# Cross-attention and spectral FFN on one core: setup rebuilt on native fp32 products, the first keys placed by copies, the last tiles in a written-out order

## The chip, the cores and the metric

One NeuronCore of one Trainium2 chip runs the whole kernel. The metric is the device time of one execution in microseconds (us), the median of the runs shown. A second number is the span of one profiled execution, from its first to its last instruction.

## The reference, cut to what matters

```python
def _xattn(query, key, value, Wq, bq, Wk, bk, Wv, bv, Wo, bo):   # 16 heads of 32
    q = query @ Wq.T + bq; k = key @ Wk.T + bk; v = value @ Wv.T + bv
    scores = einsum('bqhd,bkhd->bhqk', q, k) / sqrt(32)
    return einsum('bhqk,bkhd->bqhd', softmax(scores), v) @ Wo.T + bo
def _ffn(x, w_freq_real, w_freq_imag, bias):
    w = complex(w_freq_real, w_freq_imag)
    return real(ifft(fft(x) @ w)) + bias
x = x + _xattn(_layernorm(x), ctx_1024, ctx_1024, Wq, bq, Wk, bk, Wv, bv, Wo, bo)
x = x + _ffn(_layernorm(x), w_freq_real, w_freq_imag, bias)
```

x is 8 x 1024 x 512 in fp32, ctx_1024 is 8 x 64 x 512.

## The kernel before

**Tiles and stages.** The 8192 rows of x are 64 tiles of 128 rows. Each tile passes through a pipeline of stages: first layernorm, queries, scores, softmax, values, output projection with residual, second layernorm, the FFN product with residual, store. All products of this pipeline are made of fp16 halves: each operand is scaled by a power of two and split into a high and a low fp16 part, and three of the four products of parts are summed in PSUM (PASSES). High parts are made by ScalarE (ACT), low parts by VectorE (DVE) or GpSimd (POOL). Activations are turned by DMA transposes that SyncE (SP) issues: turn_n1, turn_q, turn_p, turn_o, turn_n2. A wait with no operation behind it shows as a line of its own on SP.

**Order.** Nothing is scheduled at run time. Each engine has its own instruction list. Its function step(b, k), built by staged, runs its stages for different tiles: in step k TensorE (PE) makes scores of tile k-1, queries of k+2, values of k-3, project of k-5 and forward of k-7. DVE's step k is, in this order: stat1 of tile k+7, result k-8, maximum and shift k-1 (row maximum of the scores, subtraction), reciprocals k-3, take_q k+2, take_o k-3, o_rest k-4, residual k-5, moments1, p_rest k-1, stat2 and moments2 k-5. ACT's step k holds first_norm k+5, exponentials and p_high k-1, second_norm k-6 and the high halves. POOL's holds the low halves of n1, q and n2, the two deviations, add_bo (k+2) and add_bias (k-7). Engines are tied by semaphores. steps() writes out steps up to 7, loops over six batches of eight, and writes out the rest, up to step 71, whose stages past tile 63 are left out.

**Setup.** What the pipeline needs first is made between the steps -8 to 7, in an order written by hand in each engine's block:
- Keys and values: PE transposes the context (turn), ACT and DVE split it and the weights into fp32r parts (key_weight_high and _rest, value_weight_high and _rest), and key_products and value_products make 48 fp32r products each (L1044, L1055). ctx is loaded row by row, and one buffer, weight_raw, holds Wk, Wv and Wo in turn.
- The scale of each operand is a power of two from its largest magnitude: own_peak (DVE, L770) reduces 128x2048 elements to one per partition, share_peak (PE, L1096) spreads it over the partitions with the identity, power and gain (DVE, L777 to L785) make the factor.
- keys_high and split_rest split the keys into kv_parts, stack_keys (SP) places them by eight DMAs in key_stack, place_first_keys copies the first batch. Only then can scores(0) run.
- The values are split the same way and spread into value_blocks (spread_high on ACT, L621; spread_rest on DVE, L800).
- The FFN matrix: POOL folds the weights (fold_rows_plus, fold_rows_minus, fold_columns, fold_rest), then spectrum(n) and matrix(n), n = 0 to 3, are products with a table of cosines, L1070 and L1085, in fp32r. Each leaves two halves, which ACT copies (odd) and DVE adds and subtracts (L821, L959). spectrum(2) waits for the sums of spectrum(0). Order before: spectrum 0, 1 after step 1, 2, 3 after step 2, matrix 0, 1 after step 3, 2, 3 after step 4, matrix_gain after step 5, matrix_rest after DVE's step 6.

Of the kernel before, what the change touches and what calls it, by code (L numbers as in the profile page):

```python
# [19 lines left out]
F32 = mybir.dt.float32  # L20
# [13 lines left out]
TOP = 13  # L34
# [32 lines left out]
def xattn_ffn_kernel(nc, x, ctx, Wq, bq, Wk, bk, Wv, bv, Wo, bo, w_halves, w_middle, w_edge, bias, cos_sin, identity, out):  # L67
    B, S, D = x.shape
    KEYS = ctx.shape[1]
# [7 lines left out]
    TILES = B * TPB  # L77
    TG = 2
# [10 lines left out]
    with stack:  # L89
# [21 lines left out]
        peaks = sb("peaks", [P, 3, 8], F32)  # L111
        powers = sb("powers", [P, 8], F32)
        gains = sb("gains", [P, 3, 8], F32)
        factors = sb("factors", [P, 4], F32)
        minus_half = sb("minus_half", [P, 2], F32)
# [23 lines left out]
        sb("first_rows", [P, 4, TG, D], F32, early)  # L139
        ctx_raw = sb("ctx_raw", [P, C, D], F32, early)  # L140
        ahead = sb("ahead", [P, 2, 2, D], F32, early)
        turned = sb("turned", [P, 2, C, D], F32R, early)
        spectra = turned
        weight = sb("weight", [P, 2, C, D], F32R, early)
        weight_raw = sb("weight_raw", [P, C, D], F32, early)
        with nc.sbuf_tensor("plus", [P, 2, 2, D], F32) as plus:
            pass
        fold_low = sb("fold_low", [P, 2, 2, D], F32R, early)
        bv_rows = sb("bv_rows", [P, D], F32, early)
        sb("between", [P, D], F32, early)  # L150
        with nc.sbuf_tensor("mirror", [P, 2, 2, D], F32) as mirror:
            pass
        fold_high = sb("fold_high", [P, 2, 2, D], F32R, early)
        trig = sb("trig", [P, 2, 2, 2, HALF], F32R, early)
        sums = sb("sums", [P, 2, D], F32, early)
        odd = sb("odd", [P, 2, HALF], F32, early)
        early.close()
        folds = ahead[:].rearrange("p s y (n o) -> p s y n o", o=P)
        fold_parts = [whole[:].rearrange("p s y (n o) -> p s y n o", o=P) for whole in (fold_high, fold_low)]
# [24 lines left out]
        ctx_in, wk_in, wv_in, trig_in, ident_in = map(sem, ("ctx_in", "wk_in", "wv_in", "trig_in", "ident_in"))  # L184
        fold_in, middle_in, edge_in, wq_in, wo_in = map(sem, ("fold_in", "middle_in", "edge_in", "wq_in", "wo_in"))
        cols_in, bq_in, bv_in, rows_in = map(sem, ("cols_in", "bq_in", "bv_in", "rows_in"))

        turn_made, key_made, value_made, g_made, a_made = map(sem, ("turn_made", "key_made", "value_made", "g_made", "a_made"))
        turn_hi, turn_lo, key_kept, value_kept = map(sem, ("turn_hi", "turn_lo", "key_kept", "value_kept"))
        wk_hi, wk_lo, wv_hi, wv_lo = map(sem, ("wk_hi", "wk_lo", "wv_hi", "wv_lo"))  # L190
        wq_hi, wq_lo, wo_hi, wo_lo = map(sem, ("wq_hi", "wq_lo", "wo_hi", "wo_lo"))
        trig_hi, trig_lo, plus_made, minus_made, fold_made, cols_hi, cols_lo = map(
            sem, ("trig_hi", "trig_lo", "plus_made", "minus_made", "fold_made", "cols_hi", "cols_lo"))
        g_odd, g_sum, g_hi, g_lo, a_odd, a_sum = map(sem, ("g_odd", "g_sum", "g_hi", "g_lo", "a_odd", "a_sum"))
        peak_own, peak_all = ([sem(f"{name}_{col}") for col in range(7)] for name in ("peak_own", "peak_all"))
        chain, peak_taken = sem("chain"), sem("peak_taken")
        q_gain, k_gain, o_gain, v_gain, a_gain = map(sem, ("q_gain", "k_gain", "o_gain", "v_gain", "a_gain"))
        query_ready = sem("query_ready")
        kv_hi, kv_lo, keys_spread, values_spread = map(sem, ("kv_hi", "kv_lo", "keys_spread", "values_spread"))
# [32 lines left out]
        def steps(eng, step, first):  # L232

            for k in range(first, TPB):
                step(0, k)
            with eng.Fori(1, B - 1) as b:
                for k in range(TPB):
                    step(b, k)
            for k in range(TPB * (B - 1), TILES + STORE):
                step(0, k)  # L240
# [26 lines left out]
        PQ, PB, PK, PV, PO, PA, PBIAS = range(7)  # L267
        SCORES, PROJ, FFN, QUERY = range(4)
        KEY_BANK = (4, 5, 6, 7)
        VALUE_BANK = (4, 5, 6, 7)  # L270
        SPECTRUM_BANK = (1, 2, 1, 2)
        MATRIX_BANK = (2, 3, 2, 3)
        SHARED = (PBIAS, PQ, PK, PO, PV, PA)

        def shared_peaks(col):

            return ps_spare[:, P * (col % 4):P * (col % 4) + P]
# [8 lines left out]
        def _(sp):  # L286
            for done in y_out:
                sp.sem_inc(done, 16)
            weight_rows = "(r p) f -> p r f"

            sp.dma_start(ctx_raw[:], ctx.rearrange("b k f -> (b k) f").rearrange(weight_rows, p=P)).then_inc(ctx_in, 16)
            sp.dma_start(ident[:], identity).then_inc(ident_in, 16)
            sp.dma_start(weight_raw[:], Wk.rearrange(weight_rows, p=P)).then_inc(wk_in, 16)
            sp.dma_start(wq_raw.rearrange("p (c n) -> p c n", c=C), Wq.rearrange(weight_rows, p=P)).then_inc(wq_in, 16)
            sp.dma_start(bq_rows[:], bq.partition_broadcast(P)).then_inc(bq_in, 16)
            sp.dma_start(bk_cols[:], bk).then_inc(cols_in, 16)

            def load_setup():

                sp.dma_start(sums[:].rearrange("p a n -> p (a n)"), cos_sin).then_inc(trig_in, 16)  # L300
# [3 lines left out]
                sp.dma_start(bv_rows[:], bv.partition_broadcast(P)).then_inc(bv_in, 16)  # L304
# [3 lines left out]
            def load_values():  # L308
                sp.wait_ge(wk_hi, 1)
                sp.wait_ge(wk_lo, 1)  # L310
                sp.dma_start(weight_raw[:], Wv.rearrange(weight_rows, p=P)).then_inc(wv_in, 16)
# [91 lines left out]
            for k in range(TPB):  # L403
                step(0, k)
# [835 lines left out]
```

## Time and profile before

| | us |
|---|---|
| median of 3 runs (lowest, highest) | 730.43 (730.19, 730.58) |
| the profiled execution's own time | 728.62 |
| its span | 726.8 |
| PE busy | 651.9 (90%) |
| DVE busy | 622.6 (86%) |
| POOL busy | 592.8 (82%) |
| ACT busy | 423.2 (58%) |
| mean granted clock of TensorE | 0.974 of full |

The profiled execution took 1.8 us less than the median of the runs. Busy shares are means over the span. The page's 40 slices show three stretches: a setup in which PE has between 3 and 8 tenths of a slice, a long even middle at 9 tenths, and a tail of two slices in which every engine falls off. Which stretch a change touches decides which of them counts.

### The profile page before, as it was taken

What the parts mean: (1) busy time and instruction counts of PE and PEld (TensorE: products, weight loads), DVE (VectorE), ACT (ScalarE), POOL (GpSimd) and SP (SyncE); (2) the same over time, 40 slices, a digit from 0 to 9 for tenths busy, and PEclk for the clock granted to TensorE, in tenths of its full rate; (3) what the DMA queues carried; (4) which work ended last, traced back from release to release, by engine and by line L of the source; (5) the groups of instructions that cost most, each with busy time, mean ns of one, the idle gap of its engine ahead of it and who ended that gap; (6) DMA issues with size and microseconds to landing.
All of it is one profiled execution on the core that took longest, in us unless ns stands there. A gap on an engine that the chain in (4) does not pass through costs nothing.

```text
span 726.8 us, 18240 instructions
## 1 busy us (share of the span) xinstructions
PE 651.9 (90%) x6108; PEld 337.9 (46%) x6108; DVE 622.6 (86%) x911; ACT 423.2 (58%) x562; POOL 592.8 (82%) x664
## 2 busy tenths in 40 slices
PE   3884887798999999999999999999999999999885
PEld 2552664344444444444444444444444444454432
DVE  4677889999889999989899998989898889899842
ACT  3535776665665666666666655666656666655510
POOL 3878885998787989899989998899989998974533
PEclk8897899999999999999999999999999999999988
DMA  8682677999999999999999999999999999999962
GB/s 324 228 209 67 111 155 150 176 212 213 204 225 218 226 214 213 213 222 221 221 208 222 218 212 220 214 222 217 221 213 214 214 219 185 204 195 191 192 107 87
DMA packets 418454, 145.26 MB, mean 200 GB/s; under 512 B 405106, under 2 KB 406770, under 8 KB 418164
## 3 DMA queue, kind: packets, MB, share of 16 engines
q1 hardware_dynamic: 418420, 144.83, 95.9%
q8 instruction: 19, 0.31, 0.2%
q14 instruction: 15, 0.12, 0.0%
HBM read 25.77 MB, written 16.78 MB: 59 GB/s over the span
## 4 chain that ended last, share of the span: by engine, by line
SPq 27%; DVE 20%; issue 15%; DMA 12%; PE 11%; POOL 9%; ACT 3%; DVEq 1%; POOLq 0%; ACTq 0%
DMA rows<-in_x_dram 8%; SPq L385 7%; SPq L371 4%; SPq L345 4%; SPq L378 4%; DVE most L893 4%; SPq L339 4%; PE ps_proj L1149 4%; PE ps_ffn L1160 4%; DVE o_parts L755 3%; POOL n_parts L422 3%; PE ps_q L1124 3%; DMA n2T<-n_parts 2%; DVE rows L878 2%; DVE rows L941 1%
## 5 line engine op out<-in xcount | busy, mean ns | idle before, releaser
L1160 PE MATMUL ps_ffn<-ffn,n2T 128*128 128x512 f16 x768 | 178.7, 383 | 25.6 <-DMA n2T<-n_parts 24.0
L1149 PE MATMUL ps_proj<-WoT,oT 128*128 128x512 f16 x768 | 178.8, 383 | 8.8 <-DMA oT<-o_parts 8.7
L1124 PE MATMUL ps_q<-WqT,n1T 128*128 128x512 f16 x768 | 180.0, 385 | 4.9 <-DVE WqT L791 2.9
L422 POOL TENSOR_TENSOR n_parts<-n,n_parts 128x512 f16<-128x512 f32 x128 | 155.7, 1233 | 32.7 <-ACT n_parts L552 32.7
L661 ACT ACTIVATE prob<-shifted,factors 128x1024 f32<-128x1024 f32 x64 | 73.6, 1150 | 177.9 <-DVE shifted L899 177.9
L1160 PEld LDWEIGHTS ps_ffn<-ffn,n2T 128*128 128x128 f16 x768 | 71.1, 98 | 130.9 <-DMA n2T<-n_parts 37.6
L501 POOL TENSOR_TENSOR rows<-rows,bias_rows 128x512 f32 (+1 forms) x64 | 114.9, 1795 | 0.0
L1149 PEld LDWEIGHTS ps_proj<-WoT,oT 128*128 128x128 f16 x768 | 71.1, 98 | 87.6 <-DMA oT<-o_parts 10.1
L1124 PEld LDWEIGHTS ps_q<-WqT,n1T 128*128 128x128 f16 x768 | 70.7, 99 | 86.8 <-issue 6.4
L929 DVE SCALAR_TENSOR_TENSOR prob_parts<-prob,prob_parts 128x1024 f16<-128x1024 f32 x64 | 93.6, 1462 | 5.5 <-ACT prob_parts L667 5.5
L422 POOL TENSOR_TENSOR q_parts<-q_sum,q_parts 128x512 f16<-128x512 f32 x64 | 87.5, 1366 | 0.0
L513 POOL TENSOR_TENSOR rows<-rows,bo_rows 128x512 f32 (+1 forms) x64 | 85.5, 1336 | 0.3
L552 ACT ACTIVATE n_parts<-n 128x512 f16<-128x512 f32 x128 | 79.7, 622 | 2.7
L899 DVE TENSOR_TENSOR shifted<-ps_s,most 128x1024 f32<-128x1024 f32 x64 | 78.4, 1225 | 2.7
L893 DVE TENSOR_REDUCE most<-ps_s 128x16 f32<-128x1024 f32 x64 | 77.7, 1214 | 0.0
L905 DVE BATCH_NORM_STATS2 stats<-rows 128x6 f32 (+1 forms) x64 | 44.2, 691 | 37.9 <-DMA rows<-in_x_dram 34.6
L635 ACT ACTIVATE n<-rows,minus_mean,rstd 128x512 f32 (+1 forms) x64 | 51.6, 806 | 43.0 <-POOL minus_mean L494 43.0
L667 ACT ACTIVATE prob_parts<-prob 128x1024 f16<-128x1024 f32 x64 | 67.6, 1057 | 3.1
L755 DVE TENSOR_TENSOR o_parts<-o_rows,o_parts 128x512 f16<-128x512 f32 x64 | 65.2, 1018 | 0.0
L643 ACT ACTIVATE n<-rows,minus_mean,rstd 128x512 f32 (+1 forms) x64 | 51.2, 800 | 20.9 <-POOL minus_mean L475 20.9
L1137 PEld LDWEIGHTS ps_o<-value_blocks,probT 128*128 128x128 f16 x1536 | 55.0, 97 | 14.8 <-DMA probT<-prob_parts 0.5
L878 DVE SCALAR_TENSOR_TENSOR rows<-ps_ffn,factors,rows 128x512 f32 (+1 forms) x64 | 47.1, 735 | 14.0 <-PE ps_ffn L1160 13.5
(121 smaller groups left out, 783.7 us busy)
## 6 DMA issues: line engine op xcount, KB each, us to landing
rows<-in_x_dram SPq DMA_DIRECT2D x32, 512.0 KB, 4.2
out_dram<-rows SPq DMA_DIRECT2D x32, 512.0 KB, 3.6
ctx_raw<-in_ctx_dram SPq DMA_DIRECT2D x1, 1024.0 KB, 5.2
weight_raw<-in_Wk_dram SPq DMA_DIRECT2D x1, 1024.0 KB, 7.4
ffn<-in_Wq_dram SPq DMA_DIRECT2D x1, 1024.0 KB, 9.6
ahead<-in_w_halves_dram SPq DMA_DIRECT2D x1, 1024.0 KB, 13.4
mirror<-in_w_halves_dram SPq DMA_DIRECT2D x1, 1024.0 KB, 15.4
weight_raw<-in_Wv_dram SPq DMA_DIRECT2D x1, 1024.0 KB, 11.0
```

The lines of the kernel that those rows point to most:

```text
L422: return pool.tensor_tensor(to, whole, high, ALU.subtract)
L501: pool.tensor_tensor(row, row, bias_rows[:], ALU.add).then_inc(x2b_made, 1)
L513: pool.tensor_tensor(row, row, bo_rows[:], ALU.add).then_inc(xb_made, 1)
L552: return act.activation(to, whole, ACT.Copy)
L661: act.activation(prob[:], shifted[:].rearrange("p h n -> p (h n)"), ACT.Exp, scale=factors[:, SCORES:SCORES + 1]).then_inc(p_made, 1)
L755: return dve.tensor_tensor(to, whole, high, ALU.subtract)
L893: dve.tensor_reduce(most[:, t % 2], scores, AX.X, ALU.max).then_inc(s_max, 1)
L899: dve.tensor_tensor(shifted[:], scores, most[:, t % 2].unsqueeze(2).to_broadcast([P, HEADS, KEYS]), ALU.subtract).then_inc(s_shifted, 1)
L929: dve.scalar_tensor_tensor(out=prob_parts[:, t % 2, LOW], in0=prob[:], scalar=2.0 ** P_GAIN, in1=prob_parts[:, t % 2, HIGH], op0=ALU.mult, ...
L1124: last = pe.matmul(ps_q[:], n1T[:, t % 2, left, c], WqT[:, right, c], start=(c == 0 and i == 0), stop=(c == C - 1 and i == 2))
L1149: last = pe.matmul(ps_proj[:], oT[:, t % 2, left, c], WoT[:, right, c], start=(c == 0 and i == 0), stop=(c == C - 1 and i == 2))
L1160: last = pe.matmul(ps_ffn[:], n2T[:, t % 2, left, c], ffn[:, right, c], start=(c == 0 and i == 0), stop=(c == C - 1 and i == 2))
```

## The change

**Setup.** The context comes transposed from the host, Wk and ctx come in quarters (load_keys(c)), and key_products(c) takes one quarter each: 4 products of 128x512 in plain fp32, 16 in all. value_products(r) is 4 such products and a fifth that adds bv from a single row, 20 in all. spectrum and matrix use the fp32 operands directly, 4 products of 256 columns each, 16 per phase. The fp32r splits are gone, with the transposes, take_value and fold_rest, trig_rest, spectrum_rest. In place of own_peak ACT sums magnitudes (total: ACT.Abs with accum_out) for keys, values, Wo and the matrix; Wq and bq keep a maximum on DVE. share sends 2, 4, 1, 4 and 1 columns. Wk, Wv and Wo have buffers of their own. TOP goes from 13 to 14.

**First keys.** first_keys_high and first_keys_rest place the first batch with 4 copies on ACT and 8 on DVE, scores(0) waits for these (first_placed) and stack_keys(h) moves behind steps 1 to 3, split in four.

**Values.** take_value(r), spread_value(r) (ACT) and value_rest(r) (DVE, four 64x256 operations) place one r at a time straight from PSUM.

**Order of the setup.** All four spectrum run after step 3, all four matrix after step 4, matrix_factors and matrix_rest after step 5 on every engine. add_bo moves from tile k+2 to tile k-2 in POOL's step.

**Tail.** The written-out steps end at step 63 (PE: 64), and each engine has a list of its own for the rest. The last two tiles are stored one by one.

```diff
 # the loads, in SP's order
+            load_keys(0)
+            load(0, 0)
+            load_keys(1)
+            load_queries()
+            sp.dma_start(bq_rows[:], bq.partition_broadcast(P)).then_inc(bq_in, 16)
+            load_keys(2)
+            load_keys(3)
+            load(0, 2)
+            turn_n1(0, 0)
+            turn_n1(0, 1)
+            load_values()
+            load(0, 4)
+            load_spectrum()
+            load(0, 6)
+            turn_n1(0, 2)
+            turn_q(0, 0)
+            load_projection()
...
 # PE, setup
+            key_products(0)
+            key_products(1)
+            pe.wait_ge(ident_in, 16)
+            share("query", q_peak, 2)
+            key_products(2)
+            key_products(3)
+            share("key", k_peak, C)
             step(0, -2)
             value_products(0)
+            step(0, -1)
             value_products(1)
+            step(0, 0)
             value_products(2)
+            share("projection", o_peak, 1)
+            step(0, 1)
             value_products(3)
+            share("value", v_peak, C)
             step(0, 2)
             step(0, 3)
+            for n in range(C):
+                spectrum(n)
             step(0, 4)
+            for n in range(C):
+                matrix(n)
             step(0, 5)
+            share("matrix", a_peak, 1)
...
 # ACT, setup
+            step(0, -1)
+            value_total(0)
+            step(0, 0)
+            value_total(1)
+            projection_weight_total()
+            keys_high()
+            value_total(2)
+            projection_weight_high()
+            step(0, 1)
+            value_total(3)
+            take_value(0)
+            spread_value(0)
+            take_value(1)
+            step(0, 2)
+            spread_value(1)
+            take_value(2)
+            spread_value(2)
+            take_value(3)
+            step(0, 3)
+            spread_value(3)
...
 # DVE, setup
             step(0, 0)
+            keys_rest()
+            projection_factors()
+            projection_weight_rest()
             step(0, 1)
+            value_factors()
+            value_rest(0)
+            value_rest(1)
             step(0, 2)
+            value_rest(2)
+            value_rest(3)
             step(0, 3)
+            for n in range(C):
+                spectrum(n)
             step(0, 4)
+            for n in range(C):
+                matrix(n)
             step(0, 5)
+            matrix_factors()
+            matrix_rest()
             step(0, 6)
...
 # SP, tail (T is 63)
+            turn_o(0, T - 3)
+            turn_n2(0, T - 5)
+            turn_p(0, T)
+            turn_o(0, T - 2)
+            store(0, T - 6)
+            turn_o(0, T - 1)
+            turn_n2(0, T - 4)
+            turn_n2(0, T - 3)
+            turn_o(0, T)
...
 # DVE, tail
+            result(0, T - 7)
+            maximum(0, T)
+            shift(0, T)
+            reciprocals(0, T - 2)
+            take_o(0, T - 2)
+            o_rest(0, T - 3)
+            residual(0, T - 4)
+            p_rest(0, T)
+            o_rest(0, T - 2)
+            stat2(0, T - 4)
+            moments2(0, T - 4)
+            for t in range(T - 1, T + 1):
+                result(0, t - 5)
+                reciprocals(0, t)
+                take_o(0, t)
+                o_rest(0, t)
+                after_projection(t - 2)
...
 # PE, tail
+            step(0, TILES)
+            for t in range(T - 1, T + 1):
+                values(0, t)
+                project(0, t - 2)
+                forward(0, t - 4)
+            project(0, T - 1)
+            project(0, T)
+            for t in range(T - 3, T + 1):
+                forward(0, t)
```

## Rows read from the trace of the kernel before

**Rows 1.** Windows: span; busy of PE, PEld, DVE, ACT, POOL; PEclk; DMA share, GB/s.
```profile
24.00:63.30 39.30, 27.52 (x118) 18.18 (x118) 30.91 (x52) 18.83 (x21) 29.03 (x23) 0.93 0.62 162
85.80:137.00 51.20, 39.31 (x466) 24.82 (x468) 47.42 (x75) 34.92 (x49) 38.09 (x40) 0.97 0.83 155
174.00:650.00 476.00, 460.06 (x4528) 227.48 (x4530) 434.51 (x635) 298.41 (x405) 423.68 (x485) 1.00 1.06 215
```

**Rows 2.** Waits, 170 to 640 us: total us, times, longest us.
```profile
DVE stats L905 <- DMA rows<-in_x_dram: 28.9, 19, 2.3
...
PE ps_ffn L1160 <- DMA n2T<-n_parts: 16.6, 30, 2.2
```

**Rows 3.** PE's timeline: start us, us, engine line op, operands, shapes, count.
```profile
7.28 1.06 PE L1034 MATMUL ps_proj<-ident,ctx_raw 128*128 128x128 f32 x4
8.14 1.06 PE L1034 MATMUL ps_ffn<-ident,ctx_raw 128*128 128x128 f32 x4
...
23.48 0.60 PE L1096 MATMUL ps_spare<-ident,peaks 128*128 128x128 f32 x4
23.84 5.72 PE L1044 MATMUL ps_o<-turned,weight 128*128 128x512 f32 x24
```

**Rows 4.** Windows of the first 20 us (columns as in rows 1).
```profile
12.00:14.00 2.00, 0.00 (x0) 0.00 (x0) 0.86 (x2) 0.36 (x1) 0.00 (x0) 0.77 0.83 302
18.00:20.00 2.00, 2.00 (x6) 1.60 (x5) 1.76 (x5) 0.00 (x0) 1.71 (x2) 0.52 1.02 424
```

**Rows 5.** DVE's timeline: shift of tiles 0, 1 and 6 (columns as in rows 3).
```profile
66.68 1.23 DVE L899 TENSOR_TENSOR shifted<-ps_s,most 128x1024 f32<-128x1024 f32 x1
...
84.57 1.23 DVE L899 TENSOR_TENSOR shifted<-ps_s,most 128x1024 f32<-128x1024 f32 x1
...
140.34 1.23 DVE L899 TENSOR_TENSOR shifted<-ps_s,most 128x1024 f32<-128x1024 f32 x1
```

**Rows 6.** Groups by form, 0 to 150 us, DVE: busy us, mean ns | idle before.
```profile
L770 DVE TENSOR_REDUCE peaks<-wide 128x1 f32<-128x2048 f32 x3 | 6.8, 2282 | 0.2 <-ACT wide L598 0.2
L791 DVE SCALAR_TENSOR_TENSOR ffn<-wide,gains,ffn 128x2048 f16<-128x2048 f32 x3 | 7.5, 2511 | 2.4 <-ACT ffn L553 2.4
L821 DVE TENSOR_TENSOR sums<-ps_proj,odd 128x256 f32<-128x256 f32 x4 | 1.5, 415 | 0.0
```

**Rows 7.** Groups by form, 0 to 150 us, ACT.
```profile
L552 ACT ACT_TABLE_LOAD x1 | 1.3, 1283 | 0.7 <-PEq L1213 0.7
L553 ACT ACTIVATE ffn<-wide,gains 128x2048 f16<-128x2048 f32 x3 | 6.0, 1998 | 5.1 <-DVE gains L785 5.1
L598 ACT ACTIVATE wide<-ps_s,bk_cols 128x512 f32<-128x512 f32 x2 | 1.4, 688 | 4.5 <-PE ps_s L1044 4.5
L581 ACT ACTIVATE odd<-ps_proj 128x256 f32<-128x256 f32 x2 | 0.7, 372 | 0.0
```

**Rows 8.** Groups by form, 0 to 150 us, POOL.
```profile
L422 POOL TENSOR_TENSOR fold_low<-ahead,fold_high 128x2048 fp32r<-128x2048 f32 x1 | 4.5, 4515 | 0.0
```

**Rows 9.** DMA issues, 0 to 110 us: count, KB, us from issue to landing.
```profile
ffn<-in_Wq_dram SPq DMA_DIRECT2D x1, 1024.0 KB, 9.6
```

**Rows 10.** The chain that ended last, from 640 us: start us, us, what.
```profile
684.23 2.30 SPq L385
...
687.39 5.80 DMA oT<-o_parts
...
693.24 5.30 PE ps_proj L1149 x12
...
702.21 1.13 DVE o_parts L755
...
706.96 2.78 PE ps_proj L1149 x12
...
715.51 3.03 DMA n2T<-n_parts
...
718.59 4.31 PE ps_ffn L1160 x12
```

More of the change, by code:

```diff
@@ L33 @@
 LN_GAIN = 10
-TOP = 13
+TOP = 14
 P_GAIN = 14
@@ L238, in steps @@
                     step(b, k)
[L239 removed]
+            for k in range(TPB * (B - 1), TILES):
                 step(0, k)
@@ L568, in trig_high @@
-            def trig_high():
-                act.wait_ge(trig_in, 16)
-                high(trig[:, HIGH].rearrange("p y s n -> p (y s n)"), sums[:].rearrange("p a n -> p (a n)")).then_inc(trig_hi, 1)
-            def take_fold_high():
-                act.wait_ge(fold_made, 6)
-                high(fold_high[:].rearrange("p w y n -> p (w y n)"), ahead[:].rearrange("p w y n -> p (w y n)")).then_inc(cols_hi, 1)
+                return act.activation(to, whole, ACT.Identity, bias=0.0, scale=gains[:, col:col + 1])
@@ new lines, in total, with query_weight_high, key_total @@
+            def total(to, whole, bias, junk):
+                if bias is None:
+                    return act.activation(junk, whole, ACT.Abs, accum_out=to)
+                return act.activation(junk, whole, ACT.Abs, bias=bias, accum_out=to)
+            def query_weight_high(c):
+                act.wait_ge(q_gain, 1)
+                high(WqT[:, HIGH, c], wq_raw[:, D * c:D * c + D], PQ).then_inc(wq_hi, 1)
+            def key_total(j):
+                if j == 0:
+                    act.wait_ge(cols_in, 16)
+                act.wait_ge(key_made, j + 1)
+                total(peaks[:, OWN["key"][0] + j:OWN["key"][0] + j + 1], banks[KEY_BANK[j]], bk_cols[:, j:j + 1],
+                      wide[:, j]).then_inc(k_peak, 1)
@@ L742, in _ @@
             steps(act, step, TPB)
+            second_norm(0, T - 5)
+            n2_high(0, T - 5)
+            exponentials(0, T)
+            p_high(0, T)
+            for t in range(T - 2, T + 1):
+                o_high(0, t)
+                second_norm(0, t - 2)
+                n2_high(0, t - 2)
+            for t in range(T - 1, T + 1):
+                second_norm(0, t)
+                n2_high(0, t)
         @block.vector
@@ L976, in query_weight_rest, with matrix_factors @@
-            def query_weight_rest():
-                split_rest(0, WqT[:, LOW].rearrange("p c n -> p (c n)"), wq_raw, WqT[:, HIGH].rearrange("p c n -> p (c n)"), PQ,
-                           wq_hi, wq_lo)
-            for n in range(C):
-                turn(n)
+            def matrix_factors():
+                take_tops("matrix", slice(PA, PA + 1))
+                scale_of(one(PA), a_gain)
+                link(dve.tensor_scalar(factors[:, one(FFN)], powers[:, one(PA)], 2.0 ** -(TOP + LN_GAIN) / D, None, ALU.mult))
```

742 lines of the change are left out of this document (353 added, 389 removed).

## The prediction, made before the changed kernel ran

> **What bounds the kernel now.** I read the windows first. In the middle PE is busy 97% of the time, but DVE has 91%, POOL 89%, and the DMA share is above 1 [rows 1]. The waits there show DVE waiting for loads of x and PE for transposes [rows 2]: PE, DVE and the DMA queue hold one another, and the middle has one pace, which none of the edits touches (TOP is a number, and add_bo has several tiles of slack on either side). So I take the middle as a block that moves as a whole, and ask when the setup hands over to it and how long the tail is. Next come the setup's landmarks: shift(0) ends at 66.68 + 1.23 = 67.9 us, shift(1) at 85.8, shift(7) at 141.6 [rows 5]. Before shift(1) every engine waits a third of the time or more somewhere; from 85.8 to 137 DVE is busy 93% of the time [rows 1], so in that stretch what DVE is given, and what it is made to wait for, sets the pace. Last comes the chain of the tail [rows 10].
>
> **Price of an fp32 product.** Four fp32 transposes of 128 columns start every 8.14 - 7.28 = 0.86 us, 0.215 each. The shared peaks are true fp32 products: two of 128 columns (four records) hold PE from 23.48 to 23.84 before the next work, at most 0.60, that is 0.18 to 0.30 each [rows 3]. I take 0.215 per 128 columns (the two rows agree around it) and 0.86 per 512. An fp32r product of 512 columns took 5.72 / 24 = 0.24. So keys become 16 x 0.86 = 13.8 us in place of 48 x 0.24 = 11.5, values 20 x 0.86 = 17.2 in place of 11.5, and spectrum and matrix 16 x 0.43 = 6.9 each. PE gets some 8 us more product time and loses about 4 us of transposes. This lies mostly beside waits, so PE's sum says little: the order must be walked.
> All this holds at the full clock. After PE had been idle from about 10 us to 16 us the granted clock read 0.77 falling to 0.52 (half, 1.2 GHz) and it stayed there until about 20 us, some 4 us of work [rows 4]. Hence any phase of the new order that follows a long wait pays double for its first 4 us.
>
> **The setup up to shift(1).** Wq, the third megabyte in the queue, landed at 2.52 + 9.6 = 12.1 us [rows 9], 2.6 to 3 us per megabyte. In the new order the first quarter of keys is there at about 5 us, Wq at 10.4, the last quarter at 14. Keys 0 and 1 run 5 to 12. DVE's maximum over Wq (2.3 [rows 6]) ends at 13, share at 13.5, keys 2 and 3 end at 20.5. WqT is complete at about 18 (high parts 2.0 on ACT [rows 7], low parts beside them on DVE). Key totals 0.69 each [rows 7], the last one exposed, and share: queries(0) starts at 22. Then PE's own list is the chain: queries(0) to 24.7, value_products(0) 4.3, queries(1) 2.6, (1) 4.3, queries(2) 2.6: 38.4, value_products(2) to 42.7. ACT follows: take_q and q_high of tile 2 at 40.2, value_total(1) 0.6, the total over Wo 2.0, keys_high 2.0: 44.8. DVE: keys_rest 2.4, factors 1.1; ACT: Wo high 2.0; DVE: Wo low 2.4 to 3.4 (53), stat1, maximum, shift 3.0. **shift(0) ends at 56.3 instead of 67.9.** The first keys (12 copies; no such row; between 0.15, DVE's shortest operation, and 0.4 each, by the 128x256 rows [rows 6, 7]) end before 32 even at the upper end, while scores(0) runs at 43.3: hidden. stack_keys, eight DMAs that stood ahead of turn_n1(3) and turn_q(0), now waits behind step 1 and is needed at step 7 only: free. POOL: fold_rest (4.5 [rows 8]) and five more low parts are gone, and fold_columns ends near 55, before spectrum needs it: hidden.
> Then value_total(3) stands on ACT behind exponentials(0) and p_high(0), so at 60.2, and PE sits in share("value") from 51 to 60.3 with scores(1) behind it. It comes back at half clock: 2.2 us for four columns. Factors 1.4, take_value 0.6, value_rest(0) and (1): four operations of 64x256 each; the nearest rows are 128x256 at 0.415 [rows 6]; half the partitions gain nothing on DVE, so I take 0.38, bounds 0.2 and 0.6. With stat1, maximum and shift 3.0: **shift(1) ends at 70.8 instead of 85.8, a lead of 15.0 us.**
>
> **From shift(1) on the lead is spent.** Intervals from one shift to the next, before (eight such rows in the view of rows 5, of which the first two and the last stand there) and new:
> - 1 to 2: 8.5 before. New: exp, p_high, two high parts 3.3, spread_value(1) 1.2, take_value(2) 0.6; value_rest(2) to 6.65; spread_value(2), take_value(3) to 6.9; value_rest(3) to 8.45; 3.0 more: 11.5.
> - 2 to 3: 8.55 before. New: spectrum(0) and (1) have run, but their sums stand behind DVE's step 3 and their copies behind ACT's: 6.05. spectrum(2) may only start now, PE has been idle for 9 us and is at half clock: 3.5, then 2.0 for (3), copy and sums 1.1, then 3.0: 15.7.
> - 3 to 4: 10.85 before (with a 2.3 maximum on DVE). New: matrix(2) starts at 4.9 after the sums of (0), (3) ends at 8.3, sums 9.35, plus 3.0: 12.35.
> - 4 to 5: 8.75 before. New: step 5 to 5.5, factors to 6.4, ACT's high part 2.0 to 8.4, matrix_rest 2.3 to 10.7 (it no longer overlaps with step 6), plus 3.0: 13.7.
> - 5 to 6: 9.8 before, with matrix_rest in it. New 7.8. From 6 to 7, 9.3 before, I take 8.8, as the DMA queue has less of a backlog, and again 0.7 less after that.
> The sum of these up to shift(6) is 61.05 against 46.45: 14.6 of 15.0 us are given back. With the 1.2 after it **the setup gains 1.6 us.** Sum of the bounds: value_rest +-1.4 twice, the clock 2 to 4 us (at full clock spectrum(2), (3) take 2.1 less, and values and shares 1), copies 0 or 1 us, the accumulator read of each total unknown, 0 to 0.2 us (a short operation), ten times. I keep -6 to +9.
>
> **The tail.** Before, tile 63's scores start at 673.9. turn_p(63) is issued at 684.23, behind turn_n2(58), and turn_o(61) at 687.39, landing after 5.80. project(61) starts at 693.24, after 3.4 us of idle PE, at half clock (5.30 instead of 2.6). o_rest(63) stands on DVE behind result(59), so at 702.21, and project(63) ends at 709.7; the last transpose lands at 718.5 and forward(63) takes 4.31 at half clock; span 726.8 [rows 10].
> New, in the same frame: n2_rest(58) ends at 681.5, turn_p(63) at 682.8, turn_o(61) at 684.9, landing at 689, where PE is just ready (values(63) ends at 689.1). project(61) to 691.7, forward(59) to 694.7, project(62) to 697.3; o_rest(63) is done at 692.5, so project(63) runs at once, to 699.9: 9.8 us earlier. The last tile's chain behind it: residual, stat2, moments 1.7, POOL 3.3 (add_bias(62) now stands ahead of deviation2(63), 1.2 us more than before), second_norm and high parts 1.45, n2_rest 1.15, transpose 3.3: 710.8. forward(63) 2.7 to 4.3, result 0.75, store of half the bytes 2.6 to 3.1: 717 to 719. **The tail gains 8.8 us** (7.5 to 10; without the clock loss at project(61) coming back it is all there; if oT(61) lands as late as before only 3 remain).
>
> **Sum.** 726.8 - 1.6 - 8.8 = 716.4 of span. The runs' median lies 3.6 above the span: 720.0. I take 719.5, as the store of half a group may be hidden a little more.
>
> **A rule on tables.** The trace has one table load of 1.28 us [rows 7], before the first activation, and no row shows Abs. The Trainium skill, "ScalarE: Activation LUTs", in its section on table sets, says that cheap functions, abs among them, are in every set as filler; by it no load is added and the sum stays. Against it stands only that nothing here shows it.
>
> **Rivals.**
> - **B, the setup keeps its lead** (0.22). If the copies and sums of spectrum and matrix overlap better than walked, or PE keeps its clock, 6 to 12 us of the 15 remain. For: at full clock 3 us fall away at once. Against: DVE's list is in order and already 93% busy. 705 to 714, say 710.
> - **C, slower: PE at half clock through the values** (0.09). PE waits for DVE, ACT or loads between its products, so value_products(0) to (2), which are on the chain up to shift(0), run at 1.2 GHz: 15 x 0.86 = 12.9 us more. 719.5 + 12.9 = 732.4. It decides from 10.9 us on. Against: in the new list PE waits less than 2 us between 5 and 42 us, and 24 to 63 us read 0.93 before with more waits [rows 1].
> - **D, the tail's order changes little** (0.12): oT(61) still lands at 692 or later, since probT and a store hold the queue. Gain 3 in place of 8.8: 725.
> - **E, a table swap** (0.05): five swaps between Abs and Exp on the path from the first total to exponentials(4), 5 x 1.28 = 6.4: 726.
> - **A, as summed** (0.52), its own range 714 to 725.
> Range: A, most of B, D and E, 708 to 728; C and the low end of B are left out. A measurement can tell about 0.2% (1.5 us) from no change. Slower 0.09 (C), same 0.03 (between E and C), faster 0.88.
>
> **What would show it.** shift(0) near 56, shift(1) near 71, shift(6) near 132 or a little before; idle DVE ahead of the sums of spectrum(2) and ahead of matrix_rest; PE at 0.5 when spectrum(2) starts; one table load; scores(0) not waiting for first_placed; in the tail project(61) within 0.5 us of values(63), and 43 to 45 us from the last scores to the end, against 52.9. Wrong would be: fp32 products of 512 columns away from 0.86 us, a middle that runs at another pace, or a wait for keys_spread.

## The result, and the profile after

The changed kernel took 741.47 us (median of 4 runs, 738.41 to 742.37) against 730.31 (4 runs, 728.91 to 730.58) for the kernel before on the same chip: ratio 1.0151, 95% interval 1.0121 to 1.0180. It is slower by 1.5%, where 719.5 and a gain of 1.5% had been forecast, and outside the range of 708 to 728. The profiled execution has a span of 739.4 us (before 726.8).

The windows of the changed kernel, columns as in [rows 1]. The second window runs from the end of shift(1), now 79.9, to 137:

```profile
24.00:63.30 39.30, 31.80 (x124) 12.83 (x123) 26.06 (x37) 19.38 (x30) 28.98 (x23) 0.96 0.62 181
79.90:137.00 57.10, 40.16 (x362) 26.24 (x362) 37.82 (x67) 31.27 (x49) 19.64 (x23) 0.86 0.56 113
174.00:650.00 476.00, 459.15 (x4528) 226.90 (x4526) 432.89 (x634) 298.91 (x405) 426.63 (x493) 1.00 1.07 215
```

The middle is as before: PE 459.2 busy against 460.1, DVE 432.9 against 434.5. The stretch behind shift(1) isn't: DVE, which was busy 93% of it in [rows 1], is now busy 37.82 / 57.10 = 66%, and the granted clock fell from 0.97 to 0.86. Nobody is short of an engine there; everybody waits.

DVE's timeline of the changed kernel, shift of tiles 0, 1 and 6:

```profile
62.50 1.23 DVE L954 TENSOR_TENSOR shifted<-ps_s,most 128x1024 f32<-128x1024 f32 x1
...
78.69 1.22 DVE L954 TENSOR_TENSOR shifted<-ps_s,most 128x1024 f32<-128x1024 f32 x1
...
144.10 1.22 DVE L954 TENSOR_TENSOR shifted<-ps_s,most 128x1024 f32<-128x1024 f32 x1
```

The first two lines stand against those of [rows 5]. The third line there is headed tile 6 but is shift(7), which ends at 141.6; shift(6) of the kernel before is this line, and ends at 132.3:

```profile
131.04 1.22 DVE L899 TENSOR_TENSOR shifted<-ps_s,most 128x1024 f32<-128x1024 f32 x1
```

The landmarks worked out from such rows (start of the row plus 1.23), in us. "End" is the end of the span; each column is one profiled execution:

| | before | forecast | after |
|---|---|---|---|
| shift(0) | 67.9 | 56.3 | 63.7 |
| shift(0) to (1) | 17.9 | 14.5 | 16.2 |
| shift(1) to (6) | 46.5 | 61.05 | 65.4 |
| shift(6) to (60) | 520.9 | 519.7 | 523.3 |
| shift(60) to the end | 73.6 | 64.8 | 70.8 |
| span | 726.8 | 716.4 | 739.4 |

After against forecast: 7.4 + 1.7 + 4.4 + 3.6 + 6.0 = 23.1 us, which is the whole miss of the span. The median missed by 22.0, as it lies 2.1 us above the span and not the 3.1 that were added. Some steps held. Two rows of PE's timeline give the fp32 product (each row is two products, in four records, with 1.72 us from start to start: 0.86 each), and one row of the groups by form of ACT shows the only table load:

```profile
16.88 1.88 PE L1104 MATMUL ps_s<-ctx_raw,wk_raw 128*128 128x512 f32 x4
18.60 1.88 PE L1104 MATMUL ps_o<-ctx_raw,wk_raw 128*128 128x512 f32 x4
```
```profile
L685 ACT ACT_TABLE_LOAD x1 | 1.3, 1283 | 0.7 <-PEq L1284 0.7
```

**The first keys.** The chain of waits of the changed kernel (start us, us, what) between the first high part and queries(2):

```profile
29.64 0.43 DVE key_first L814
...
30.10 1.21 DVE batch_keys L880
...
31.34 4.46 DVE batch_keys L880
...
35.83 1.08 DVE batch_keys L880
...
36.94 2.27 DVE batch_keys L880
...
39.25 1.07 DVE batch_keys L885
...
41.79 0.66 DVE q_sum L942
...
42.59 4.45 PE ps_q L1188 x12
```

The eight copies of 32x256, called hidden in the prediction, are on the chain for 11 us. POOL's timeline shows what paces them:

```profile
30.08 1.15 POOL L464 TENSOR_TENSOR q_parts<-q_sum,q_parts 128x512 f16<-128x512 f32 x1
31.19 4.52 POOL L472 TENSOR_TENSOR plus<-ahead,mirror 128x2048 f32<-128x2048 f32 x1
35.67 1.16 POOL L464 TENSOR_TENSOR n_parts<-n,n_parts 128x512 f16<-128x512 f32 x1
36.78 2.35 POOL L478 TENSOR_TENSOR mirror<-mirror,ahead 128x1024 f32<-128x1024 f32 x1
39.08 1.16 POOL L464 TENSOR_TENSOR n_parts<-n,n_parts 128x512 f16<-128x512 f32 x1
```

POOL's operations end at 31.23, 35.71, 36.83, 39.13 and 40.24; DVE's copies end at 31.31, 35.80, 36.91, 39.21 and 40.32, 0.08 us behind each. One copy passes per operation of POOL, whatever its length. The last three copies, with POOL idle, took 0.22 each. DVE's take_q(1), which stands behind the copies, so starts at 41.71, and PE's next queries, after 3.76 us of idle PE, run at half clock (4.45 us instead of 2.76).

**Behind shift(1).** Rows of PE's and of DVE's timeline, in brackets the idle time before and who ended it:

```profile
67.72 2.08 PE L1159 MATMUL ps_spare<-ident,peaks 128*128 128x128 f32 x8 [8.04 <-ACT odd L591]
...
100.17 3.78 PE L1133 MATMUL ps_spare<-trig,ahead 128*128 128x256 f32 x8 [10.37 <-DVE spectra L926]
...
137.90 1.03 PE L1176 MATMUL ps_s<-batch_keys,qT 64*128 64x64 f16 x32 [5.65 <-DVE shifted L954]
```
```profile
99.36 0.76 DVE L926 TENSOR_TENSOR spectra<-ps_spare,odd 128x256 f32<-128x256 f32 x2 [2.36 <-ACT odd L665]
...
104.40 0.76 DVE L926 TENSOR_TENSOR spectra<-ps_spare,odd 128x256 f32<-128x256 f32 x2 [3.63 <-ACT odd L665]
...
132.05 2.71 DVE L1026 SCALAR_TENSOR_TENSOR ffn<-wide,gains,ffn 128x2048 f16<-128x2048 f32 x1 [2.08 <-ACT ffn L586]
```

Nearly all of it was walked in the prediction, and each wait that it named is there: PE idle ahead of spectrum(2), at half clock when it starts, DVE idle ahead of its sums and ahead of matrix_rest. Each interval but the last is somewhat longer than walked.

**The tail.** The chain of waits of the changed kernel, against [rows 10]:

```profile
703.08 0.19 DVE moments L1005
...
704.58 0.82 ACT n L693
...
705.96 0.62 ACT o_parts L585
...
707.76 0.75 DVE rows L996
...
709.26 0.19 DVE moments L1005
...
712.14 0.62 ACT o_parts L585
...
713.95 0.75 DVE rows L996
```

PE's timeline: values(63), project(61), project(63) and the last forward:

```profile
708.75 0.89 PE L1206 MATMUL ps_o<-value_blocks,probT 128*128 128x66 f16 x24
709.48 2.75 PE L1218 MATMUL ps_proj<-WoT,oT 128*128 128x512 f16 x12
...
718.82 2.76 PE L1218 MATMUL ps_proj<-WoT,oT 128*128 128x512 f16 x12 [1.08 <-DMA oT<-o_parts]
...
733.27 2.76 PE L1229 MATMUL ps_ffn<-ffn,n2T 128*128 128x512 f16 x12 [1.73 <-DMA n2T<-n_parts]
```

project(61) now stands right behind values(63) at full clock, as foreseen. The chain, though, goes round DVE, POOL and ACT every 6.2 us (709.26 - 703.08). From the last scores (692.05) to the end of the span it is 47.4 us, where 43 to 45 had been forecast.

### The profile page after: what moved, and what is told of

Same layout as the page of the kernel before. It is cut to its first block, busy times and chain, and to the rows that moved or that the text cites. A ratio compares the mean times of both kernels' runs of the same rounds, so it can differ in the third digit from the quotient of the medians.

```text
span 739.4 us, 18150 instructions
## 1 busy us (share of the span) xinstructions
PE 665.6 (90%) x6048; PEld 330.7 (45%) x6048; DVE 614.7 (83%) x914; ACT 426.1 (58%) x592; POOL 573.8 (78%) x660
## 4 chain that ended last, share of the span: by engine, by line
SPq 25%; DVE 19%; PE 17%; issue 14%; DMA 11%; POOL 8%; ACT 5%; DVEq 1%; POOLq 0%; ACTq 0%
SPq L390 7%; DMA rows<-in_x_dram 5%; PE ps_q L1188 4%; PE ps_proj L1218 4%; SPq L374 4%; SPq L383 4%; PE ps_ffn L1229 4%; SPq L346 4%; SPq L340 4%; DVE o_parts L814 4%; DMA n2T<-n_parts 4%; DVE most L948 3%; POOL n_parts L464 3%; DVE rows L996 2%; POOL rows L530 1%
## 5 line engine op out<-in xcount | busy, mean ns | idle before, releaser
L464 POOL TENSOR_TENSOR n_parts<-n,n_parts 128x512 f16<-128x512 f32 x128 | 153.9, 1219 | 54.3 <-ACT n_parts L585 54.3
L1188 PE MATMUL ps_q<-WqT,n1T 128*128 128x512 f16 x768 | 183.0, 390 | 3.8 <-DVE q_sum L942 3.8
L1229 PEld LDWEIGHTS ps_ffn<-ffn,n2T 128*128 128x128 f16 x768 | 71.1, 98 | 128.6 <-DMA n2T<-n_parts 35.4
L984 DVE SCALAR_TENSOR_TENSOR prob_parts<-prob,prob_parts 128x1024 f16<-128x1024 f32 x64 | 91.3, 1426 | 4.3 <-ACT prob_parts L717 4.3
L542 POOL TENSOR_TENSOR rows<-rows,bo_rows 128x512 f32 (+1 forms) x64 | 81.3, 1271 | 0.5
L516 POOL TENSOR_SCALAR vareps<-moments 128x2 f32<-128x2 f32 x32 | 19.7, 617 | 54.3 <-DVE moments L964 52.6
L1206 PEld LDWEIGHTS ps_o<-value_blocks,probT 128*128 128x128 f16 x1536 | 54.9, 97 | 14.7 <-DMA probT<-prob_parts 0.4
```

Source lines behind the costliest of these rows:

```text
L464: return pool.tensor_tensor(to, whole, high, ALU.subtract)
L542: pool.tensor_tensor(row, row, bo_rows[:], ALU.add).then_inc(xb_made, 1)
L984: dve.scalar_tensor_tensor(out=prob_parts[:, t % 2, LOW], in0=prob[:], scalar=2.0 ** P_GAIN, in1=prob_parts[:, t % 2, HIGH], op0=ALU.mult, ...
L1188: last = pe.matmul(ps_q[:], n1T[:, t % 2, left, c], WqT[:, right, c], start=(c == 0 and i == 0), stop=(c == C - 1 and i == 2))
L1229: last = pe.matmul(ps_ffn[:], n2T[:, t % 2, left, c], ffn[:, right, c], start=(c == 0 and i == 0), stop=(c == C - 1 and i == 2))
```

## The experiments

Ratios are to the kernel before on the same chip. Two profiled executions of one kernel (before with the new tail, below) differ by 2.2 us at shift(0), so single landmarks are read to about 2 us and intervals are preferred.

**1. The eight copies on ScalarE.** The new setup, with DVE's eight copies on ACT behind its own four:

```diff
 # ACT, after its four copies of the high part
+                act.wait_ge(first_lo, 1)
+                for h in range(HPC):
+                    act.activation(batch_keys[first:first + HD, 0, 1, h // 2::2], key_first[..., LOW], ACT.Copy)
...
 # DVE
-                    dve.tensor_copy(batch_keys[first + HD:first + 2 * HD, 0, 0, h // 2::2], key_first[..., HIGH])
-                    dve.tensor_copy(batch_keys[first:first + HD, 0, 1, h // 2::2], key_first[..., LOW])
```

> The changed kernel (741.5 us) with the eight DVE copies of the first keys given to ScalarE. Theory 1, blocked copies: four fp16 copies on DVE took 9.11 us instead of 1.8, as each ended only when an operation of GpSimd ended, and take_q(1) with queries(2) stood behind them. Then shift(0) ends 6 to 7 us earlier (at about 57 us instead of 63.7), and this lead is carried through: about 735 us. Theory 2, a spent lead: after shift(1) the order of value, spectrum and matrix sets the pace and swallows an earlier start: 740 to 741 us, with shift(6) unchanged at 145.

Measured: 736.64 us, ratio 1.0105 (1.0071 to 1.0139), shift(0) at 59.5 instead of 63.7. All twelve copies took 1.73 per four on ACT (0.43 each), with POOL at the same work. Expected had been 6 to 7 us at shift(0); it is 4.2, though queries(2) ends 5.5 us earlier (41.40 against 46.86). shift(6) ends at 141.4 instead of 145.3, so the lead is carried through, against theory 2. So about 3.4 us of the time (0.0046 of the ratio) were these eight copies; the two intervals overlap, and the size is no surer than that. The four kernels below that keep this edit end shift(0) at 59.6 to 61.9; the two others with the copies on DVE and POOL as it was, at 64.7 and 64.8.

**2. POOL's long operations later.** The other half of the same cause: the copies stay on DVE, POOL does fold_rows_plus and fold_rows_minus(0) behind its step 0.

```diff
 # POOL, setup
-            fold_rows_plus()
...
-            fold_rows_minus(0)
...
+            fold_rows_plus()
+            fold_rows_minus(0)
```

> The changed kernel with fold_rows_plus and fold_rows_minus(0) moved behind GpSimd's step 0, and DVE's eight copies left where they are. Theory 1, a copy ends only when the GpSimd operation beside it ends: with no operation of 4.5 or 2.35 us beside them the first four copies take 2 to 4 us in place of 9.11, and shift(0) ends near 59. Theory 2, these copies are slow by their own form (32 partitions to other partitions): 9 us again, shift(0) at 63.7.

Measured: one run of 737.73 us, too few for a ratio. DVE's timeline, the same eight copies:

```profile
30.76 1.96 DVE L880 COPY batch_keys<-key_first 32x256 f16<-32x256 f16 x4
32.76 0.96 DVE L885 COPY batch_keys<-key_first 32x256 f16<-32x256 f16 x4
```

2.9 us in all where it had been 9.11 and 1.82. POOL's q_parts ended at 31.89 in this trace and POOL was then idle until 33.67: the first copy waited out one operation, the others none. Nothing on DVE was touched, so POOL's operations held the copies. shift(0) ended at 62.2, where near 59 had been expected, and shift(6) at 143.4, against 145.3: about half of what the move to ACT gave. The traces show where the rest went. queries(2) ended 4.8 us earlier than in the changed kernel (42.03 against 46.86), but then the low part of all keys on DVE met one of the operations that had been moved. Rows of this experiment, then of the changed kernel:

```profile
49.27 2.35 POOL L478 TENSOR_TENSOR mirror<-mirror,ahead 128x1024 f32<-128x1024 f32 x1
49.34 4.42 DVE L814 TENSOR_TENSOR ffn<-wide,ffn 128x2048 f16<-128x2048 f32 x1 [6.27 <-ACT ffn L585]
```
```profile
52.78 2.35 DVE L814 TENSOR_TENSOR ffn<-wide,ffn 128x2048 f16<-128x2048 f32 x1 [4.87 <-ACT ffn L585]
52.94 3.20 POOL L464 TENSOR_TENSOR q_parts<-q_sum,q_parts 128x512 f16<-128x512 f32 x1
```

In experiment 2 POOL started first, and DVE's operation took 4.42 us instead of 2.35. In the changed kernel DVE started first, and POOL's took 3.20 instead of 1.15. Each time the second ended about its own length behind the end of the first.

**3. The tail alone, and the setup alone.** First the kernel before with only the written-out order (without the two add_bo that belong to the new setup), then the changed kernel with the tail of before:

```diff
 # kernel before, every engine, behind the steps up to 63
+            turn_o(0, T - 3)
+            turn_n2(0, T - 5)
+            turn_p(0, T)
... (and the lists of POOL, ACT, DVE and PE, as in the change)
```

> The kernel before (730.3 us) with the written-out order of the last tiles alone (without the two add_bo of tiles 62 and 63, which run at k+2 there). My prediction's term for the tail: 8.8 us, 721.5. By the changed kernel's own rows 5.9 us: 724.4. Rival, no gain by itself: 730.

Measured: 723.41 us, ratio 0.9924 (0.9895 to 0.9953).

> The changed kernel with the tail of before (steps up to 71, each engine's written-out list taken out, add_bo at k-2 kept). From shift(63) to the end before took 50.3 us, the changed kernel 44.4. Theory, the written list is worth what it shows: 741.5 + 5.9 = 747.4 us. Rival, the list only shifts waits that add_bo at k-2 brought in: 741 to 744 us.

Measured: 742.59 us, ratio 1.0177 (1.0133 to 1.0222). So the tail alone is a gain of 0.8%, and the setup alone (with add_bo at k-2) a loss of 1.8%. The list's 5.9 us were not to be had on the new setup: 747.4 had been expected without it, and 742.59 lies in the range of the rival, 741 to 744. From shift(60) to the end the kernel before with the new tail took 67.8 us against 73.6, a gain of 5.8, on the new setup 70.8 against 73.0, a gain of 2.2. From shift(63) on it is 49.1 us before, 43.3 with the new tail and 43.2 in the changed kernel, but 45.4 on the new setup with the tail of before. No kernel of this study was measured faster than the kernel before with the new tail. It ran again beside experiment 8:

> The kernel before with the written-out tail alone, again, beside the variant of the new setup with its round trips apart. If the new setup's lead is worth something once its round trips are apart, that variant is faster than this one; by the ends of shift(6) so far (133.7 against 132.4) this one is ahead by 1 to 3 us: ratio 0.992 here.

Measured: 723.48 us, ratio 0.9924 (0.9898 to 0.9949); from shift(60) to the end 66.7. Experiment 8, the best kernel with the new setup, has 0.9938 (0.9908 to 0.9968) beside it. The two can't be told apart, so even in a better order the new setup shows no gain over the old one.

**4. add_bo back behind its tile.** The changed kernel, with add_bo at tile k+2 again from step 8 on; four calls in a row catch up behind step 7:

```diff
 # POOL
+            for t in range(TPB - 2, TPB + 2):
+                add_bo(0, t)
+            step = staged((7, n2_rest), (-4, n1_rest), (6, deviation2), (-2, add_bo), (-1, q_rest), (7, add_bias), (-7, deviation1))
```

> The changed kernel with add_bo moved back to tile k+2 from step 8 on (four calls catch up after step 7), so that no add_bo stands in the last steps. Theory 1: add_bo in steps 62 to 65 lengthens DVE's o_rest (1.56 us instead of 0.68) and deviation2, so that oT(59) and oT(61) land late; from shift(60) to the end 3 us less: 738.5 us. Theory 2: those waits come from the DMA queue alone: 741.5 us.

Measured: 740.52 us, ratio 1.0169 (1.0131 to 1.0208), not to be told from the changed kernel. From shift(60) to the end the traces show 66.4 instead of 70.8 us, from shift(6) to (60) 524.7 instead of 523.3; the times of all the runs show 1 us between the two kernels, inside the intervals. Whether add_bo early causes the longer tail stays open: from shift(60) to (63) five of the six traces with add_bo at k-2 show 27.6 to 28.4 us and one 25.7, of the seven with k+2 six show 23.5 to 24.9 and one 27.0.

**5. The last total first.** Experiment 1, and on ACT value_total(3) ahead of step 1 rather than behind exponentials(0) and p_high(0):

```diff
 # ACT
+            value_total(3)
             step(0, 1)
-            value_total(3)
```

> The kernel of e1 (copies on ScalarE, ratio to before 1.0105) with value_total(3) ahead of ScalarE's step 1, so that share(value) doesn't wait behind exponentials(0) and p_high(0). Theory, a list order sets the lead: PE's wait of 8.6 us and its half-clock share (2.08 us) shrink, value_factors follows step 1 of DVE at once, shift(1) ends some 3.5 to 4 us earlier (at 72 instead of 75.7), total 3 to 4 us less: ratio about 1.005. Rival, ScalarE's wait for V3 delays exponentials(0) as much: unchanged, 1.0105.

Measured: 733.36 us, ratio 1.0074 (1.0051 to 1.0097). From shift(0) to (1) it took 13.6 us instead of experiment 1's 16.2, so the total had held share("value") for 2.6 us; from shift(1) to (6) 66.2 against 65.7. Most of it is kept over this stretch, but shift(6) itself (141.7) isn't earlier than experiment 1's 141.4, as shift(0) was 2.4 later in this trace. The ratios differ by 0.0031, 2.3 us where 3 to 4 had been expected, and their intervals overlap; the 2.6 us from shift(0) to (1) are the firmer number.

**6. The round trips apart.** Experiment 5, with spectrum(0) and (1) behind step 2 and matrix_rest behind step 6, on every engine:

```diff
-        SPECTRUM_BANK = (3, 1, 3, 1)
+        SPECTRUM_BANK = (3, 6, 3, 1)
...
 # PE, ACT (spectrum_odd) and DVE
+            spectrum(0)
+            spectrum(1)
             step(0, 3)
-            for n in range(C):
-                spectrum(n)
+            spectrum(2)
+            spectrum(3)
...
 # DVE
-            matrix_rest()
             step(0, 6)
+            matrix_rest()
```

> The kernel of g1 with spectrum(0) and (1) after step 2 and (2), (3) after step 3, as a test of the round trips, and matrix_rest after DVE's step 6 as it was before. In the changed kernel the intervals of shift 2 to 3, 3 to 4 and 4 to 5 are 16.7, 12.8 and 14.8 us against 8.6, 10.8 and 8.7 before. Theory 1, each round trip between PE, ScalarE and DVE inside one step is waited out: 1 to 2 gains 1.5, 2 to 3 falls by 7 to 8, 4 to 5 by 4.5, 5 to 6 rises by 2.3: 7 to 9 us less than g1, ratio 0.993 to 0.997. Theory 2, DVE's load sets the pace whatever the order (it does the same operations): no more than 2 us less than g1.

Measured: 726.96 us, ratio 0.9990 (0.9968 to 1.0012). shift(1) to (6) took 59.3 us instead of 66.2, and shift(6) ended at 134.0 instead of 141.7. From shift(2) to (3) it fell from 17.5 to 10.3 and from (4) to (5) from 14.7 to 10.0, as theory 1 had it. From (1) to (2) and from (3) to (4) it rose, by 1.2 and 1.6 us, where theory 1 had a fall and no change, so the gain is 6.4 us of time and not 7 to 9. The same work on the same engines, 0.8% apart by where it stands in the lists; spectrum(1) and (3) no longer share a bank either. A kernel with more banks in the old order was not run, so how much the sharing of banks costs by itself is not shown.

**7. add_bo early, in pairs.** Experiment 6, with add_bo two per step in steps 4 to 7 (in place of one at k-2) and k+2 after them:

```diff
 # POOL
+            def add_two(b, t):
+                add_bo(b, 2 * t - 6)
+                add_bo(b, 2 * t - 5)
```

> The kernel of g2 with add_bo caught up two tiles a step in steps 4 to 7 and then at k+2 as before. In e4 the end from shift(60) on was 66.4 us against 70.8 in the changed kernel, but four calls in a row cost 2.8 us between shift(6) and shift(8). Theory: here GpSimd has idle time for them, so 3 to 4.4 us less than g2. Rival: they delay n1_rest and q_rest of steps 4 to 7 as much: same as g2.

Measured: 724.75 us, ratio 0.9958 (0.9933 to 0.9983). The interval overlaps that of experiment 6, so the 0.3% between them (2.2 us, where 3 to 4.4 had been expected) isn't certain.

**8. One more piece of work out of a round trip's way.** Experiment 7, with value_rest(3) behind step 3:

```diff
 # DVE
             value_rest(2)
-            value_rest(3)
             spectrum(0)
             spectrum(1)
             step(0, 3)
+            value_rest(3)
             spectrum(2)
```

> The variant with split spectra and early add_bo, with VectorE's value_rest(3) (four operations of 0.51 us) moved from ahead of its step 3 and spectrum(0) to behind step 3, ahead of spectrum(2), where the engine stood idle for 2.4 us. Theory (in the setup a round trip over three engines ends late wherever other work of one of them stands ahead of it): shift(2) and shift(3) 2 us earlier, most of it kept at shift(6), ratio to before about 0.993. Rival (the idle time there was a wait that only moves): shift(2) is earlier, shift(6) is not, ratio 0.996 as without the move.

Measured: 723.82 us, ratio 0.9938 (0.9908 to 0.9968). DVE's timeline shows that value_rest(3) now lies where the engine had stood idle for 2.37 us ahead of spectrum(2), of which 0.43 is left:

```profile
91.43 2.02 DVE L925 SCALAR_TENSOR_TENSOR value_blocks<-ps_ffn,gains,value_high 64x256 f16<-64x256 f32 x4
93.89 0.76 DVE L936 TENSOR_TENSOR spectra<-ps_spare,odd 128x256 f32<-128x256 f32 x2 [0.43 <-ACT odd L683]
```

From shift(0) to (2) 26.5 us instead of 28.4, to (3) 36.8 instead of 38.7, to (6) 71.1 instead of 74.1: the 2 us are kept, though shift(0) was 1.9 later in this trace and shift(6), at 132.6, so only 1.1 earlier. The whole ratio moved by less than its interval.

**9. The reverse, on the old setup.** The kernel before, with the four matrix phases all behind step 4 and matrix_rest ahead of DVE's step 6:

```diff
 # PE, ACT, DVE
+            step(0, 4)
             matrix(0)
             matrix(1)
-            step(0, 4)
             matrix(2)
             matrix(3)
...
 # DVE
-            step(0, 6)
             matrix_rest()
+            step(0, 6)
```

> The kernel before with one thing of the changed one: the four mixing matrices all behind step 4 on TensorE, ScalarE and VectorE, and VectorE's matrix_rest ahead of its step 6 rather than behind. Theory (what the changed kernel gives back between shift(1) and shift(6) is round trips put in a row within one step): shift(4) to shift(5) grows by 4 us or more, shift(6) ends 3 to 6 us later than before, ratio 1.004 to 1.008. Rival (the interval is set by the sum of VectorE's work alone, which is the same): shift(6) at the same time within 1 us, ratio within 0.001 of 1.

Measured: 734.63 us, ratio 1.0085 (1.0054 to 1.0116). shift(2) to (3) took 7.1 us (before 8.5), (3) to (4) 16.9 (before 10.9), (4) to (5) 13.6 (before 8.7), (5) to (6) 7.6 (before 9.8), and shift(6) ended 7.6 us later, of which 0.4 stood at shift(0) already; 3 to 6 had been expected. By these intervals some 4.7 us are the four phases in a row and 2.6 the place of matrix_rest. Rows of DVE's timeline, and of PE's:

```profile
110.10 0.76 DVE L959 TENSOR_TENSOR wide<-ps_ffn,odd 128x256 f32<-128x256 f32 x2 [2.78 <-ACT odd L630]
112.66 0.76 DVE L959 TENSOR_TENSOR wide<-ps_spare,odd 128x256 f32<-128x256 f32 x2 [1.80 <-ACT odd L630]
...
126.47 2.84 DVE L791 SCALAR_TENSOR_TENSOR ffn<-wide,gains,ffn 128x2048 f16<-128x2048 f32 x1 [2.14 <-ACT ffn L553]
```
```profile
102.05 1.60 PE L1085 MATMUL ps_spare<-trig,turned 128*128 128x256 f32 x12
106.71 2.93 PE L1085 MATMUL ps_ffn<-trig,turned 128*128 128x256 f32 x12 [3.06 <-DVE wide L959]
109.44 2.76 PE L1085 MATMUL ps_spare<-trig,turned 128*128 128x256 f32 x12
```

The kernel before, PE's matrix(2):

```profile
102.41 1.68 PE L1085 MATMUL ps_ffn<-trig,turned 128*128 128x256 f32 x12
```

With a step between them, PE's matrix(2) had its banks free when its turn came (no wait in this row), and the step's work covered DVE's wait for ACT. In a row, PE waits for DVE, DVE for ACT and ACT for PE, PE falls to half clock (2.93 and 2.76 where 1.68 and 1.60 had been enough), and queries and scores of the next tile stand behind it. This order of the matrix phases and of matrix_rest, without any new product, costs as much (0.85%) as the written-out tail saves (0.76%), and a little more than the 0.4 to 0.8% expected.

## Why the prediction was wrong, by its own steps

**"The first keys end before 32 even at the upper end: hidden."** The first step to fail. The copies were priced at 0.15 to 0.4 us each from rows of other work, and by themselves they do take 0.22. They took 10.9 us for eight, since DVE's copies wait for POOL's operations (experiments 1 and 2). POOL's fold_low of 4.5 us stood in [rows 8] as the length that such a wait can have, and the walk gave POOL no effect on DVE. On PE's rows queries(2), walked to end at 38.4, ended at 46.86, 8.5 us later: 2.0 because queries(0) started at 24.05 and not at 22, 0.9 because queries(0) took 0.2 more than walked and two value products took 4.66 and 4.64 where 4.3 had been walked, and 5.4 by the wait of 3.76 us and the half clock behind it (the last 0.1 is rounding in the walk). The steps from there to shift(0) were 1.1 shorter than walked, which leaves the 7.4. Experiment 1 takes the wait and the half clock away (queries(2) ends 5.5 us earlier) and keeps 4.2 of it at shift(0).

**"shift(1) at 70.8, a lead of 15.0 us."** It was 5.9 at 79.9. Beside the 7.4 us above, 1.7 were lost between shift(0) and (1): four operations of value_rest were taken at 0.38 each and took 0.51 (2.03 per four), a copy of spread_value 0.43 rather than 0.3, and each total has a second instruction of 0.19 us on ACT, at the upper bound that was given for it. The exposure of value_total(3) was walked as it happened, and experiment 5 shows its price, 2.6 us.

**"14.6 of 15.0 us are given back."** The mechanism was right, the size short by 4.4 us: 13.6, 16.7, 12.8, 14.7 and 7.6 us measured against 11.5, 15.7, 12.35, 13.7 and 7.8. Half of it is in shift(1) to (2), by the same operations of 0.51 and 0.43 us. The decisive thing about this step is what was done with it. It said that the changed order turns 46.5 us into 61, and set it against a lead that rested on a long walk in which nearly every error could only make the lead smaller. Experiments 6 and 9 show that the order in a row was a large part of this cost: put apart again, 6.9 us of this stretch come back; put in a row on the old setup, 7.2 are lost. It is not all of it. In experiment 8 shift(1) to (6) still takes 57.5 us against 46.5 before; a lead of 10.7 us at shift(1) is gone at shift(6) (132.6 against 132.3). Part of the work simply stands elsewhere: before, the sums of spectrum(0) and (1) began ahead of shift(1), as the row below shows, and in the new setup all of them and value_rest(2) and (3) stand behind it. No experiment took these last 11 us apart.

```profile
81.40 0.76 DVE L821 TENSOR_TENSOR sums<-ps_proj,odd 128x256 f32<-128x256 f32 x2
```

**"The middle has one pace, after that 1.2 more."** From shift(6) to (60) 523.3 against 520.9 before, rather than 1.2 less. The kernel before with the new tail took 519.2 and 522.5 in its two traces, so this term is within what two traces of one kernel differ by.

**"The tail gains 8.8 us."** A sum with one term short. project(61) does stand behind values(63), and forward and store ran as walked. But o_rest(63), forecast 18.6 us behind the start of scores(63), ended 21.9 behind it in the changed kernel (713.95, where the residual follows it, less 692.05) and 21.7 in the kernel before with the new tail. Its high part on ACT stands behind second_norm(60) in the written list, and this waits for POOL's deviation2 and DVE's moments of tile 60: the round of 6.2 us in the chain above, gone through twice. That leaves some 5.8 of 8.8 (6.9 in the second trace, of which 1.1 lie ahead of shift(63)), and experiment 3's ratio of 0.9924, 5.5 us, agrees. In the changed kernel only 2.8 are left, as the last tiles before it took 27.6 us rather than 24.6; experiment 4 could not settle why.

**The rivals.** None of the five was what happened. C, the only one on the slower side, gave the right sign by another mechanism: PE was at 0.96 and not at half clock from 24 to 63 us. D's size for the tail, 3 us, came true in the changed kernel (2.8), though oT was not what held it. The missing rival was "the lead isn't there, and what is given back is": a lead of 5.9 us with all 14.6 given back puts shift(6) 8.7 us later than before, which takes the whole of the 8.8 forecast for the tail before any other miss is counted. Both numbers stood in the prediction, and its chance of 0.09 for slower had no case in which they came apart. E, the table swaps, fell: the Trainium skill's "ScalarE: Activation LUTs", section on table sets (abs is in every set as filler), speaks against them, and the trace agrees with one load.

## What to carry to other kernels

When a change shortens one phase by a walk over many rows and lengthens another by a mechanism that can be pointed at, the second is the surer term; ask what is left if half of the first is missing. Where a phase goes PE to ACT to DVE and back to PE on few banks, try another tile's step between its parts before putting them in a row; with matrix_rest moved as well, such an order gave 6.9 us between shift(1) and (6) here and its reverse cost 7.2. An edit that places small copies on VectorE is priced by what GpSimd runs at that moment, not by their size; ScalarE took them at 0.43 us each whatever GpSimd did.

## What the runs showed of the hardware that was not expected

DVE's copies of 32x256 fp16 between buffers in SBUF ended 0.08 us behind operations of POOL five times in a row, and lasted up to 4.46 us; with POOL idle they took 0.22. The same copies on ACT weren't affected (0.43 each). The Trainium skill states this in "SBUF — State Buffer", section "Who interferes with whom": copies in a fast two-port mode share a port pair with GpSimd, the one that comes second is blocked until the other's instruction ends, and by that rule the trace agrees, though no row shows the mode of these copies. By the same section an operation of VectorE with both inputs in SBUF contends with one of GpSimd that reads SBUF. The low part of the keys is such an operation: 2.35 us when it started first and 4.42 when POOL's had (experiment 2), and by that rule the trace agrees. The low parts of o_parts, 0.68 us in 17 rows of the changed kernel and up to 1.75 in others, may be the same; no run here took POOL away from them.

Half clock came back behind waits of PE in the setup: 3.76 us idle, then 4.45 us for queries that take 2.76; in experiment 9, 3.06 us idle, then 2.93 us for products that take 1.68.
